# Attention maxima from 64-row products, both query tiles in the two row halves of TensorE

**Profiler page.** One profiled execution on the slowest core, in us unless ns is written; L12 is line 12 of the kernel. 1 busy time (PEld: TensorE's weight loads), 2 busy tenths in 40 slices (PEclk: granted clock), 3 DMA queues, 4 the chain that ended last, 5 costly groups with the idle time before them and its releaser, 6 DMA issues.

```text
span 105.0 us, 2320 instructions; the slowest of 8 cores (104.0 to 105.0 us)
## 1 busy us (share of the span) xinstructions
PE 96.8 (92%) x867; PEld 71.3 (68%) x867; DVE 67.9 (65%) x157; ACT 55.1 (52%) x81; POOL 73.6 (70%) x86
## 2 busy tenths in 40 slices
PE   5969999999999999999999999999999999996910
PEld 2334536866887798699589779859957968562910
DVE  4201969396989599599869959959960022954551
ACT  2335663573467396667358629634736838711400
POOL 3026259908999989989998997998999999202020
PEclk9999999999999999999999999999999999999997
DMA  2989710010000000000000000001000000000001
GB/s 17 261 251 300 282 44 6 0 32 0 0 0 6 0 0 9 0 1 0 3 4 6 0 0 0 6 0 1 0 6 1 0 0 0 6 0 0 0 3 50
DMA packets 5983, 3.41 MB, mean 32 GB/s; under 512 B 4273, under 2 KB 5011, under 8 KB 5972
## 3 DMA queue, kind: packets, MB, share of 16 engines
q1 hardware_dynamic: 5784, 2.96, 11.4%
q10 hardware_dynamic: 188, 0.30, 1.0%
HBM read 2.88 MB, written 0.13 MB: 29 GB/s over the span
## 4 chain that ended last, share of the span: by engine, by line
PE 78%; issue 7%; DMA 5%; DVE 4%; ACT 1%; POOLq 1%; POOL 1%; SPq 0%; DVEq 0%
PE ctx_ps L760 17%; PE mscore L714 16%; PE score L750 15%; PE score L751 14%; DMA xT_sb<-in_xT 5%; PE score L650 3%; PE misc L823 3%; DVE mx_part L472 2%; PE ctx_ps L672 2%; PE misc L657 2%; PE score L664 1%; PE mscore L767 1%; ACT p_f L438 1%; POOLq L79 1%; POOL rstd L360 1%
## 5 line engine op out<-in xcount | busy, mean ns | idle before, releaser
L472 DVE TENSOR_REDUCE mx_part<-mscore 128x1 f32<-128x512 f32 x64 | 42.8, 689 | 10.9 <-PE mscore L714 9.4
L438 ACT ACTIVATE p_f<-score 128x1024 f32<-128x1024 f32 x32 | 32.6, 1025 | 15.8 <-PE score L751 15.7
L341 POOL TENSOR_TENSOR p_half<-p_f 128x512 f32<-128x512 f32 x30 | 38.9, 1296 | 2.2 <-ACT p_f L438 2.2
L750 PE MATMUL score<-q_hl,k_hi 128*128 128x256 f32 x128 | 33.5, 286 | 0.3 <-ACT p_f L438 0.2
L751 PE MATMUL score<-q_hm,k_lo 65*128 65x256 f32 x128 | 33.1, 284 | 0.0
L714 PE MATMUL mscore<-k_hi,q_hh 128*128 128x512 f32 x64 | 26.8, 432 | 0.4
L751 PEld LDWEIGHTS score<-q_hm,k_lo 65*128 65x128 f32 x128 | 24.3, 190 | 2.0
L750 PEld LDWEIGHTS score<-q_hl,k_hi 128*128 128x128 f32 x128 | 24.4, 191 | 1.6 <-issue 0.8
L350 POOL TENSOR_TENSOR p_fold<-p_half 128x256 f32<-128x256 f32 x30 | 22.3, 742 | 2.3
L760 PE MATMUL ctx_ps<-p_f,vals 128*32 128x256 f32 x256 | 18.9, 382 | 0.0
L714 PEld LDWEIGHTS mscore<-k_hi,q_hh 128*128 128x128 f32 x64 | 11.9, 189 | 5.9 <-issue 5.3
(11 more groups left out here) (108 smaller groups left out, 89.5 us busy)
## 6 DMA issues: line engine op xcount, KB each, us to landing
xT_sb<-in_xT SPq DMA_DIRECT2D x4, 256.0 KB, 6.0
vw_sb<-in_vw SPq DMA_DIRECT2D x1, 708.0 KB, 9.0
wint<-in_ffw SPq DMA_DIRECT2D x1, 576.0 KB, 10.1
qw_sb<-in_qw ACTq DMA_DIRECT2D x1, 264.0 KB, 3.6
q_hm<-shift SPq DMA_DIRECT2D x14, 0.5 KB, 2.0
den<-ctx_sb SPq DMA_DIRECT2D x14, 0.5 KB, 2.0
resid<-in_x SPq DMA_DIRECT2D x1, 128.0 KB, 8.9
out<-resid SPq DMA_DIRECT2D x2, 64.0 KB, 1.6
```

The lines of the kernel that those rows point to most:

```text
L341: nc.gpsimd.tensor_tensor(p_half[g % 4][:, :], p_f[g % NP][:, 0:2 * T], p_f[g % NP][:, 2 * T:4 * T], ALU.add).then_inc(half_ok, 1)
L438: nc.scalar.activation(p_f[g % NP][:, :], score[g % 2][:, :], ACT.Exp, scale=SCALE).then_inc(pf_ok, 1)
L472: nc.vector.reduce_max(mx_part[:, hd * TT + t, c:c + 1], bank(4 + n % 2), AX.X).then_inc(piece_max, 1)
L750: nc.tensor.matmul(o, k_hi2[:, kt], q_hl[:, head_cols(hd)], start=True, stop=False)
```

**Timings so far.**

| what | value |
|---|---|
| time, median of 3 runs | 106.59 us (106.58 to 106.63) |
| the profiled execution's own time | 106.83 us |
| its span, slowest core (all cores) | 105.0 us (104.0 to 105.0) |
| TensorE busy | 96.8 us (92%) |
| GpSimd busy | 73.6 us (70%) |
| VectorE busy | 67.9 us (65%) |
| ScalarE busy | 55.1 us (52%) |
| TensorE's granted clock | 0.99 to 1.0 of full speed on every core |
| one head: the first maximum behind the contraction starts at | 61.99 and again at 70.78 us |
| GpSimd's two additions of a step (lines 341 and 350, 30 of each) | 1296 and 742 ns |
| chain of waits, the share of the maxima products (line 714) | 16% |
| chain of waits, the share of the score products (lines 750 and 751) | 15% and 14% |
| chain of waits, the share of the contraction (lines 760 and 767) | 17% and 1% |

**Reference program.**

```python
c_q  = h_t @ W_DQ + b_DQ                 # 128 -> 32
c_kv = h_t @ W_DKV + b_DKV               # 128 -> 32
q = concat(heads(c_q @ W_UQ + b_UQ), heads(c_q @ W_QR + b_QR))    # 128 + 32 per head
k = concat(heads(c_kv @ W_UK + b_UK), h_t @ W_KR + b_KR)          # 128 + 32 per head
attn = softmax(q @ k.T / sqrt(160))
x = layernorm(h_t + (attn @ heads(c_kv @ W_UV + b_UV)) @ W_O + b_O)
h = silu(x @ w_gate.T / 127) * (x @ w_up.T / 127)
out = layernorm(x + h @ w_down.T / 127)
```

**Modification.** Each maxima product contracts 64 rows instead of 128: query tile 0 takes rows 0 to 63 of `q_hh` and `k_hi2`, query tile 1 rows 64 to 127. The product is now the score itself instead of twice the score, so two constants are halved or doubled to fit. In each step both products stand in front of the next step's eight score products, where before the second one stood between the two halves.

```diff
-            nc.vector.memset(k_lo1[FEAT:FEAT + 1, :].bitcast(F32), -0.5).then_inc(filled, 1)
+            nc.vector.memset(k_lo1[FEAT:FEAT + 1, :].bitcast(F32), -1.0).then_inc(filled, 1)
...
                     nc.vector.tensor_scalar(u[:, :, :], misc[:, 0:TILES].rearrange("p (t h) -> p h t", h=HEADS),
-                                            2.0, None, ALU.mult).then_inc(u_ok, 1)
+                                            1.0, None, ALU.mult).then_inc(u_ok, 1)
...
-                nc.tensor.matmul(bank(4 + n % 2), q_hh[:, tile * P:(tile + 1) * P], k_hi2[:, chunk(c)],
+                rows = slice(t * FEAT, (t + 1) * FEAT)
+                nc.tensor.matmul(bank(4 + n % 2), q_hh[rows, tile * P:(tile + 1) * P], k_hi2[rows, chunk(c)],
                                  start=True, stop=True).then_inc(piece_ok, 1)
...
                 due = pieces_at[g][PRE[3] if g == 0 else 0:]
-                for n in due[:1]:
+                for n in due:
                     piece(n)
                 if g and g + 1 < NG:
                     scores(g + 1, 0)
-                for n in due[1:]:
-                    piece(n)
-                if g and g + 1 < NG:
                     scores(g + 1, 1)
```

**Effect.** Run time went up by 5.0%.

The changed kernel takes 112.08 us (111.72 to 112.64, four runs) where the kernel before takes 106.61 us: a ratio of 1.0505, with a 95% interval of 1.0463 to 1.0548. It is 5.5 us slower.

A forecast was written before the change was run, and what follows sets the result against it. TensorE was taken to bound the kernel at 8.79 us a head; waits for VectorE's maxima leave about 8.6 us, a gain of 0.2 us. Four to five heads give some 1.0 us: 105.6 us, range 104.5 to 106.9 us.

The forecast's parts named there:

- TensorE bounds the kernel between 35 and 77 us, at 8.79 us a head: Between about 35 and 77 us TensorE is busy in every slice; four steps take 5.76 us, the rest 3.0 us.
- The two 64-row products stream side by side: In each maxima pair: two 64-row products were assumed to share one slot; no row of the profile showed such a pair.
- TensorE's need falls by 0.96 us a head, to 7.8 us: Over one head on TensorE: the shared slots save 4 x 0.24 = 0.96 us, leaving about 7.8 us; not all was expected.
- the way to the slower side: Each pair pays 0.11 us in and out, second product still waits: head grows about 0.1 us, 107.1 us; slower 0.22.
- The pair's second product waits for VectorE; six maxima take 3.9 us in a row, so a head takes 8.6 us: Second product waits for the previous pair's second maximum; the fourth pair's stands at 4.4 us; gain 0.2 us a head.
- GpSimd caps the gain near 0.5 us a head: GpSimd waits only 0.44 us once per head; its four steps of 2.04 us make 8.2 us, capping the gain.

**Why the prediction was wrong.**

The prediction was 105.6 us, a gain of 1.0 us, with 22% for slower and 107.1 us as the way to it; the time went from 106.6 to 112.1 us. The main cause is that both halves of the change cost time: TensorE pays for each turn from 128-row to 64-row products and back more than the shared slot saves, and the new order makes TensorE wait for VectorE. The changed order alone, with 128-row products, takes 108.85 us (2.0 us more than the 106.81 us of the kernel before beside it), because the second product waits for VectorE's second maximum. The 64-row shape alone costs 2.0 us where nothing waits: with a reduction of half the columns the kernel takes 107.13 us with 64-row pairs and 105.13 us with 128-row pairs in the same order. The remaining 1.5 us or so appear only with both.

- "TensorE bounds the kernel between 35 and 77 us, at 8.79 us a head" held: the time followed that head, which goes from 8.79 to 9.79 us, though TensorE's records now also cover its waits for VectorE.
- "The two 64-row products stream side by side" held. A pair takes 0.43 us to the first score, as does a single 64-row product between scores; with both products moved to the same row half the pair takes 0.66 us and the kernel 114.7 us.
- "TensorE's need falls by 0.96 us a head, to 7.8 us" failed; this is the first wrong step. It priced the pair like one 128-row product, at 0.24 us, and put the change of shape around it at nothing; only the way to the slower side had a term for it. Where nothing waits, the pair takes 0.43 us to the first score, the step into it 0.21 instead of 0.12 us, and the first score's step 0.22 instead of 0.12. From the last score in front to the second one behind that is 0.86 us against 0.71 us for two 128-row products, so a pair loses 0.15 us where 0.24 us were to be won, and a head grows by 0.43 us (9.20 against 8.77). The pair behind the contraction, where the shape changes anyway, is nearly even (0.65 against 0.69 us from its start to the second score).
- The way to the slower side named this cause, 0.11 us going into a pair and 0.11 us coming out, taken from the 0.35 us product behind the contraction, and put 0.1 us a head on it. Those two were 0.09 and 0.10 us; the head grew by 1.0 us. What it lacked is the pair's own slot, 0.43 us and not 0.24, and most of the wait. With both products in one row half the second adds 0.23 us, so a 64-row product behind another of its shape is no slower than one of 128 rows; about 0.2 us of the slot are paid once for the change of shape. TensorE's weight loads show what goes with it. In the kernel before, a score's weights are loaded while the maxima product in front still streams (the load at 63.12 us, the score at 63.35):

```profile
63.00 0.19 PEld L714 LDWEIGHTS mscore<-k_hi,q_hh 128*128 128x128 f32 x1
63.12 0.19 PEld L750 LDWEIGHTS score<-q_hl,k_hi 128*128 128x128 f32 x1
```

  In the changed kernel the load is recorded at the same instant as the score itself, 67.59 us, behind 0.24 us of idle time for which the profile shows no releaser:

```profile
66.94 0.41 PEld L715 LDWEIGHTS mscore<-k_hi,q_hh 64*128 64x128 f32 x2
67.59 0.19 PEld L751 LDWEIGHTS score<-q_hl,k_hi 128*128 128x128 f32 x1 [0.24 <-issue]
```

  The Trainium skill, page "TensorEngine Tiling (Array Packing)", section "Key Properties", says that a change of the tiling mode, as opposed to a change of tile within a mode, drains TensorE. The traces fit that: one 64-row product between 128-row scores costs 0.38 us more than one of 128 rows, and a kernel with 64-row products in the old order, which changes shape about twice as often, took 122.8 us in its one run. The 65-row score products beside 128-row ones pay nothing of the kind (steps of 0.12 us). How much of the 0.38 us is the emptying of the array and how much the weight load that no longer runs ahead, no run separates.
- "The pair's second product waits for VectorE; six maxima take 3.9 us in a row, so a head takes 8.6 us" was right in kind and failed in size. It let VectorE run without a gap through the six maxima. In fact the next pair stands behind the eight scores, which stand behind the pair's second product, so VectorE waits for the next pair (0.42 and 0.53 us) after TensorE has waited for VectorE: the sixth maximum ends 70.57 - 65.23 = 5.34 us behind the first product, not 4.4. The interleaved order had avoided this: only four scores stood between one product and the next. With 128-row products the order alone makes a head 9.20 us. With 256 instead of 512 columns to reduce nothing waits, and with 128-row products the order costs nothing: 105.13 against 105.27 us.
- Together they cost more than the sum, 1.0 us a head against 0.41 us for the order and 0.43 us for the shape. The difference lies in the waits: 0.57 us a head with 64-row pairs against 0.41 us with 128-row ones. One reason shows: from VectorE's end to the first score 0.54 us pass with 64-row products and 0.45 us with 128-row ones. It may also be that a second product that has to wait gives up its overlap with the first, which is all that the pair saves; no run measures that by itself. The 0.16 us a head make less than 1 us of the 1.5 us; the rest stays open.
- "GpSimd caps the gain near 0.5 us a head" was not put to the test, as there was no gain; GpSimd's wait grew from 0.44 to about 1.55 us a head.

**What to carry to other kernels.**

Price a row-half pair (two 64-row products side by side) by what stands around it: here one change to the 64-row shape and back cost 0.38 us and the pair saved 0.24, so a single pair between 128-row products lost. By these two numbers at least two pairs in a row, which save 0.48 us, would have to stand between two changes; that is an estimate, and no run has such a row of pairs. When two products share alternating banks with a slower reader, count what stands between the reader's end and the next product that it needs: moving the second product in front of the other work took away the slack that had hidden a reduction of 0.65 us (two take 1.29 us). And when an experiment shortens a cost to remove a wait, run the kernel before with the same cut: halving the reduction was worth 1.5 us by itself (105.27 against 106.73 us), so set against the uncut kernel before, the 2.0 us of the 64-row shape would have looked like 0.3 us (107.13 against 106.81).

**What the runs showed of the hardware.**

A cast on VectorE (`q_hm<-q_hh`) went from 0.28 to 1.01 us with no change to it. In the kernel before:

```profile
66.31 0.28 DVE L496 CAST q_hm<-q_hh 64x256 fp32r<-64x256 f32 x1
66.36 1.37 POOL L341 TENSOR_TENSOR p_half<-p_f 128x512 f32<-128x512 f32 x1
```

In the changed kernel:

```profile
70.49 1.01 DVE L496 CAST q_hm<-q_hh 64x256 fp32r<-64x256 f32 x1
70.09 1.27 POOL L341 TENSOR_TENSOR p_half<-p_f 128x512 f32<-128x512 f32 x1
```

Now it starts inside a GpSimd addition that runs until 71.36 us and ends 0.14 us behind it, at 71.50. With 64-row products in the old order it starts closer to the end of such an addition (66.86 us, the addition ends at 67.10) and again ends just behind it, at 67.26 us, after 0.40 us. Before, it started just ahead of the addition and stayed at 0.28 us, and the addition took 1.37 instead of 1.29 us. The Trainium skill, page "SBUF — State Buffer", section "SBUF: two separate sides", says that VectorE in some modes and GpSimd share a pair of ports as an exclusive lock, which whoever starts first holds for the whole instruction. The cast's times agree with that; the addition that came second grew by only 0.08 us, though the cast ran 0.23 us into it. The longer cast cost nothing here: VectorE still waits 0.86 us for the next pair.
